# A GNN kernel with two interleaved pipelines: the youngest dense group's stage first on TensorE and ScalarE

## The chip, the cores and the metric

One core of a Trainium2 chip. The metric is the device time of one execution in microseconds; of several executions the median counts.

## What is computed

Two graph layers on 50,000 nodes with 128 features each and 12,500 edges sorted by destination. Cut to what matters:

```python
# layer 0
m     = relu(concat(x[src], x[dst]) @ W_edge + b_edge)
neigh = segment_sum(m, dst)
y     = layernorm(x + relu(((1 + eps) * x + neigh) @ W1 + b1) @ W2 + b2)
# layer 1
h = y
for W, b in ((C1, c1), (C2, c2), (C3, c3)):
    h = relu(segment_sum(((h * deg_out**-.5) @ W)[src], dst) * deg_in**-.5 + b)
out = layernorm(y + h)
```

Most nodes have no incoming edge. For these `neigh` is zero and the last convolution's result is the constant relu(c3), so the whole network is a chain of dense matmuls and two layer norms on the node's own row.

## The kernel before

Two pipelines share the engines.

**Tiles.** The edges lie in T = 98 tiles of 128. Four phases run over them one after the other: `edge`, `conv1`, `conv2`, `conv3`. POOL gathers rows by indirect DMA into `gx`; the matrix `same` (lines 579, 486) sums the rows of one destination.

**Dense groups.** All nodes, treated as if they had no edge, lie in 131 groups of 384 rows (the last has 80). Their rows are overwritten afterwards, by an indirect DMA of POOL (line 816), where a node does have an edge.

**Steps.** `step_list` (line 63) gives 550 steps: per phase 98 steps plus a drain and a gap. Every engine walks the same list in `steps` (line 662). In a step an engine takes first its tile stages, oldest tile first, and then the dense stages due. A second pass over both follows for the stages in SECOND (`var`, `shift`, `var1`, `y`, `norm`). The code is static: each engine's order is fixed, and semaphores do the waiting.

**Stages of a dense group** and the step, counted from its start, in which they are due:

- TensorE: T at 0 (three transposes, line 365, into bank `into`), H at 2 (line 371, into `mid`), O at 4 (lines 381 and 383, into `out`).
- ScalarE: T_out at 1 (line 392, `into` to drT), H_out at 3 (line 397, `mid` to dhT), sd1 at 6 (line 401), sd2 at 8 (line 405), norm at 10 (line 411, three instructions, second pass).
- VectorE: stats1 (line 419) at 5, var1 (line 424) at 5 in the second pass, rsd1 (line 428) at 7, y (lines 433 to 441) at 7 in the second pass, rsd2 (line 445) at 9.
- SP: the store at 11 (line 458) and the loads of `xin` (line 453).

**Starts.** `dense_starts` (line 67): in the drain and gap of each phase a group starts every second step; within conv1 and conv2 there are 26 starts in 98 steps (3 or 4 steps apart), within conv3 8 (12 or 13 apart). So within a drain an even step of TensorE holds O of group m-2, H of m-1 and T of m, and an odd step of ScalarE holds H_out of m-1 and T_out of m; an even one sd2 of m-4 and sd1 of m-3. Within conv1 and conv2 40 steps of TensorE hold O of one group and T of the next.

**Buffers.** drT and dhT have two buffers: T_out of group m and H_out of group m wait until O of m-2 is done (`d_o`). `into` and `mid` are one bank each (dX, dH) until group 81, and `out` alternates between two. From group 81 on, when the tiles no longer use TensorE (the attribute `alone`), `into` and `mid` alternate between two banks and `out` goes around four. T waits until T_out of the group before in its bank is done, O until y of the group before in its bank is done. O of group 0 waits for the degrees (`v_deg`).

Of the kernel before, what the change touches and what calls it, by code (L numbers as in the profile page):

```python
# [23 lines left out]
GROUPS = -(-N // G)  # L24
# [20 lines left out]
SECOND = {"var", "shift", "var1", "y", "norm"}  # L45
# [17 lines left out]
def step_list():  # L63
    return [(q, t) for q in PHASES for t in range(T + DRAIN[q] + GAP[q])]


def dense_starts():

    at, starts = 0, []
    for q, t in step_list():  # L70
        if q == "edge":
            new = t >= T and t % 2 == 0
        elif t >= T:
            new = t % 2 == 0
        else:
            new = (t + 2) * BETWEEN[q] // T != (t + 1) * BETWEEN[q] // T
        if new and len(starts) < GROUPS:
            starts.append(at)
        at += 1
    assert len(starts) == GROUPS  # L80
    return starts
# [8 lines left out]
def build(nc, x, src, dst, W_edge, b_edge, W1, b1, W2, b2, eps, C1, c1, C2, c2, C3, c3, out):  # L90
# [3 lines left out]
    with ctx:  # L94
# [165 lines left out]
        def S(name):  # L260

            if name not in ev:
                ev[name] = sem(name)
            return ev[name]

        def wait(eng, semaphore, value):

            if value > 0:
                eng.wait_ge(semaphore, value)
# [33 lines left out]
        def looks_of(t):  # L303

            return [n for n in range(T) if look_at(n) == t]

        def picks_of(t):

            return [n for n in range(T) if pick_at(n) == t]

        def look_bank(n):

            return look_banks[n % LOOKS][:, 0:P + 2]

        def pick_bank(n):

            return dO[:, n % PICK_STEP * LO:(n % PICK_STEP + 1) * LO]

        def hists_of(t):

            return range(max(0, t * HIST_STEP), min(T, (t + 1) * HIST_STEP))
# [7 lines left out]
        STARTS = dense_starts()  # L329
# [326 lines left out]
        def tile_stage(eng, fns, q, n, stg):  # L656
            if q == "edge":
                fns[0](eng, n, stg)
            else:
                fns[1](eng, int(q[4]), n, stg)  # L660

        def steps(eng, fns, prep=lambda t: None, prep_first=lambda t: None):

            for at, (q, t) in enumerate(step_list()):
                if q == "edge":
                    prep_first(t)
                for second in (False, True):
                    for stg, off in sorted(TILE[q].items(), key=lambda kv: -kv[1]):  # L670
                        if (stg in SECOND) == second and 0 <= t - off < T:
                            tile_stage(eng, fns, q, t - off, stg)
                    if q == "edge" and not second:
                        prep(t)
                    for m, start in enumerate(STARTS):
                        for stg, off in DENSE.items():
                            if start + off == at and (stg in SECOND) == second:
                                fns[2](eng, Group(m), stg)

        block = ctx.enter_context(nc.Block())  # L680
# [361 lines left out]
        @block.scalar  # L1042
        def _(act):
            act.wait_ge(S("v_reach"), 1)

            def prep(t):
                for n in looks_of(t - 1):
                    act.wait_ge(s_look, n + 1)
                    wait(act, s_looked, n - SLOTS + 1)


                    nc.scalar.activation(looked[:, n % SLOTS, 0:P + 1], look_bank(n)[:, 0:P + 1], ACT.Relu,
                                         scale=-float(LO - 1), bias=reach[:, n:n + 1]).then_inc(S("a_looked"), 1)
                if t == T + 5:
                    act.wait_ge(S("v_deg"), 1)
                    nc.scalar.activation(deg[:, :], deg[:, :], ACT.Sqrt)
                    nc.scalar.activation(deg_out[:, :], deg_out[:, :], ACT.Sqrt).then_inc(s_root, 1)

            steps(act, (edge_act, conv_act, dense_act), prep)

        @block.tensor
        def _(pe):
            pe.wait_ge(s_iota, 3)
            pe.wait_ge(s_padded, 1)
            for a in range(3):
                last = nc.tensor.transpose(pX[:, a * T:(a + 1) * T], rows[:, a, :], ident[0:T, 0:T])
            last.then_inc(s_pe, 1)
            pe.wait_ge(S("v_idx"), 1)
            nc.tensor.matmul(pM[:, 0:T], last_row[:, :], cols[:, 1, :], start=True, stop=True)
            nc.tensor.matmul(pM[:, T:2 * T], first_row[:, :], cols[:, 1, :], start=True, stop=True).then_inc(s_pe, 1)  # L1070
            pe.wait_ge(S("v_bias"), 1)
            nc.tensor.matmul(hist[0:T, :], zeros[:, 0:T], zeros[:, :], start=True, stop=False)

            def prep(t):
                if t == 3:
                    pe.wait_ge(s_srt, 80)
                    nc.tensor.transpose(dX[:, 0:T], rows[:, 3, :], ident[0:T, 0:T]).then_inc(s_pe, 1)
                for n in hists_of(t - 1):
                    pe.wait_ge(s_hot, n + 1)
                    for a in range(2):  # L1080
                        last = nc.tensor.matmul(hist[0:T, a * LO:(a + 1) * LO], hot_hi[:, n % HOTS, a * T:(a + 1) * T],
                                                hot_lo[:, n % HOTS, :], start=False, stop=False)
                    last.then_inc(s_hist, 1)
                if t == HIST_END:
                    nc.tensor.matmul(hist[0:T, :], zeros[:, 0:T], zeros[:, :], start=False, stop=True).then_inc(s_pe, 1)
                for n in looks_of(t):
                    i, cs = n // BODY, slice(n % BODY * P, (n % BODY + 1) * P)
                    pe.wait_ge(s_above, i + 1)
                    wait(pe, s_looked, n - LOOKS + 1)
                    nc.tensor.matmul(look_bank(n), above[i % 2][:, cs], step_lo[:, :], start=True, stop=False)  # L1090
                    nc.tensor.matmul(look_bank(n), above[i % 2][:, cs], step_hi[:, :], start=False, stop=True
                                     ).then_inc(s_look, 1)
                for n in picks_of(t):
                    i, cs = n // BODY, slice(n % BODY * P, (n % BODY + 1) * P)
                    pe.wait_ge(s_athi, i + 1)
                    if n == 0:
                        pe.wait_ge(S("v_tab"), 1)
                    wait(pe, s_picked, n - n % PICK_STEP)
                    for h in range(2):
                        for p_ in range(2):  # L1100
                            last = nc.tensor.matmul(pick_bank(n), at_hi[i % 2][:, h, cs],  # L1101
                                                    tab_p[:, p_, h * LO:(h + 1) * LO],
                                                    start=(h == 0 and p_ == 0), stop=(h == 1 and p_ == 1))
                    last.then_inc(S("p_picked"), 1)
                if t == CONST_AT:
                    pe.wait_ge(s_picked, T)
                    pe.wait_ge(s_ci, 1)
                    nc.tensor.matmul(end_bank[:, 0:1], W1e[:, :], b2c[:, :], start=True, stop=True
                                     ).then_inc(S("p_b1d"), 1)
                if t == T:  # L1110
                    pe.wait_ge(S("v_same"), T)
                    pe.wait_ge(s_picked, T)
                    pe.wait_ge(S("v_b1d"), 1)
                    pe.wait_ge(S("v_kc"), 1)
                    nc.tensor.matmul(end_bank[0:T, 0:P], own[:, :], last_row[:, :], start=True, stop=True)
                    nc.tensor.matmul(end_bank[0:T, P:2 * P], own[:, :], first_row[:, :], start=True, stop=True
                                     ).then_inc(s_pe, 1)
                if t == T + 2:
                    pe.wait_ge(S("v_ends"), 1)
                    pe.wait_ge(S("g_runs"), 1)  # L1120
                    for a in range(2):
                        last = nc.tensor.matmul(end_bank[:, 2 * P + a * T:2 * P + (a + 1) * T], ends[:, a, :],
                                                runs[:, a, :], start=True, stop=True)
                    last.then_inc(s_pe, 1)

            steps(pe, (edge_pe, conv_pe, dense_pe), prep)


_INS = ["x", "src", "dst", "L0_gnn_W_edge", "L0_gnn_b_edge", "L0_gnn_W1", "L0_gnn_b1", "L0_gnn_W2", "L0_gnn_b2",
# [19 lines left out]
```

## Time and profile before

| | |
|---|---|
| median of 3 runs | 967.85 us |
| lowest and highest | 962.01 and 967.9 us |
| profiled execution | 965.31 us |
| its span | 963.6 us |
| its mean granted TensorE clock | 0.969 |

The span is the time from the first to the last instruction of the profiled execution; its own time lies 1.7 us above. Where a view says L381, it is line 381 of the kernel before. PE is TensorE's matmuls, PEld its weight loads, DVE VectorE, ACT ScalarE. A matmul in f32 appears as two instructions. "x3 0.97" merges three instructions that overlap at their ends.

### The profile page before, as it was taken

What the parts mean: (1) busy time and instruction counts of PE and PEld (TensorE: products, weight loads), DVE (VectorE), ACT (ScalarE), POOL (GpSimd) and SP (SyncE); (2) the same over time, 40 slices, a digit from 0 to 9 for tenths busy, and PEclk for the clock granted to TensorE, in tenths of its full rate; (3) what the DMA queues carried; (4) which work ended last, traced back from release to release, by engine and by line L of the source; (5) the groups of instructions that cost most, each with busy time, mean ns of one, the idle gap of its engine ahead of it and who ended that gap; (6) DMA issues with size and microseconds to landing.
All of it is one profiled execution on the core that took longest, in us unless ns stands there. A gap on an engine that the chain in (4) does not pass through costs nothing.

```text
span 963.6 us, 23890 instructions
## 1 busy us (share of the span) xinstructions
PE 821.7 (85%) x6260; PEld 723.6 (75%) x6260; DVE 745.8 (77%) x4197; ACT 662.1 (69%) x2096; POOL 578.6 (60%) x605
## 2 busy tenths in 40 slices
PE   0798988989989897899998999998887788888880
PEld 0697987888879796788887898896766676766660
DVE  4898988989889887777776777776998887777771
ACT  0365756666656686888897767666876678887871
POOL 3777655646555600777772777754777777775132
PEclk9999989999999999999999999999899999999995
DMA  3433334444334223566665667765545445555431
GB/s 89 139 116 118 118 100 121 129 120 132 114 123 125 69 81 107 170 190 186 192 201 158 181 190 202 197 186 161 161 138 147 131 133 167 186 179 166 152 113 40
DMA packets 119302, 137.93 MB, mean 143 GB/s; under 512 B 21264, under 2 KB 107501, under 8 KB 119172
## 3 DMA queue, kind: packets, MB, share of 16 engines
q1 hardware_dynamic: 100356, 98.57, 32.7%
q0 software_dynamic: 18816, 37.85, 15.2%
q8 instruction: 55, 0.90, 0.4%
q14 instruction: 75, 0.61, 0.2%
HBM read 79.09 MB, written 57.97 MB: 142 GB/s over the span
## 4 chain that ended last, share of the span: by engine, by line
PE 63%; DVE 20%; ACT 5%; issue 5%; DMA 3%; SPq 1%; POOL 1%; ACTq 0%; DVEq 0%; POOLq 0%
PE bank L381 11%; PE bank L383 9%; PE bank L371 7%; PE bank L589 7%; PE bank L579 5%; PE bank L1101 4%; ACT dhT L397 3%; PE bank L501 3%; PE bank L492 3%; DVE zout L436 2%; PE bank L365 2%; PE bank L588 2%; PE bank L479 2%; DMA gx<-u_dram,idx 2%; DVE dst L419 2%
## 5 line engine op out<-in xcount | busy, mean ns | idle before, releaser
L790 POOL DMA_INDIRECT gx<-in_x,idx x196 | 202.0, 1030 | 120.8 <-DVE res L543 81.2
L790 POOL DMA_INDIRECT gx<-u_dram,idx x196 | 185.0, 944 | 91.1 <-issue 45.0
L381 PE MATMUL bank<-Ix,drT 128*128 128x129 f32 (+1 forms) x784 | 160.2, 286 | 32.7 <-ACT dhT L397 18.0
L381 PEld LDWEIGHTS bank<-Ix,drT 128*128 128x128 f32 (+1 forms) x784 | 118.5, 191 | 50.6 <-ACT dhT L397 46.2
L383 PE MATMUL bank<-W2x,dhT 128*128 128x129 f32 (+1 forms) x784 | 151.9, 275 | 0.0
L419 DVE BATCH_NORM_STATS2 dst<-bank 128x6 f32<-128x128 f32 x392 | 90.7, 287 | 78.8 <-PE bank L383 76.4
L816 POOL DMA_INDIRECT out<-same,idx x98 | 96.4, 983 | 74.8 <-SPq L465 47.3
L790 POOL DMA_INDIRECT gx<-y_dram,idx x98 | 92.5, 944 | 74.9 <-DMA y_dram<-yo 45.3
L411 ACT ACTIVATE zout<-zout,drs 128x128 f32<-128x128 f32 x392 | 126.9, 388 | 0.0
L579 PE MATMUL bank<-same,gx 128*128 128x128 f32 x588 | 118.8, 286 | 6.3 <-DMA gx<-u_dram,idx 6.3
L598 DVE SCALAR_TENSOR_TENSOR aggT<-cont,aggT,bank 128x128 f32<-128x128 bf16 x294 | 99.4, 338 | 27.5 <-PE bank L579 22.4
L383 PEld LDWEIGHTS bank<-W2x,dhT 128*128 128x128 f32 (+1 forms) x784 | 119.2, 192 | 0.0
L397 ACT ACTIVATE dhT<-bank,b1d 128x384 f32<-128x384 f32 x131 | 75.3, 575 | 56.0 <-PE bank L371 55.2
L436 DVE SCALAR_TENSOR_TENSOR zout<-bank,drs,kc 128x128 f32<-128x128 f32 x392 | 112.6, 343 | 0.0
L371 PE MATMUL bank<-drT,W1e 128*128 128x384 f32 (+1 forms) x262 | 106.5, 488 | 0.0
L579 PEld LDWEIGHTS bank<-same,gx 128*128 128x128 f32 x588 | 93.5, 200 | 9.3 <-DMA gx<-u_dram,idx 8.4
L392 ACT ACTIVATE drT<-bank,b2c 128x384 f32<-128x384 f32 x131 | 75.2, 574 | 23.7 <-PE bank L365 23.1
L518 ACT ACTIVATE hT<-bank,b1c 128x256 f32<-128x256 f32 x98 | 46.1, 471 | 65.2 <-PE bank L493 65.1
L527 ACT ACTIVATE yo<-res,shift,rs 128x128 f32<-128x128 f32 x196 | 85.6, 491 | 0.0
L588 PE MATMUL bank<-bsplit,ones 96*128 96x128 bf16 x294 | 66.8, 227 | 19.9 <-DVE aggT L598 15.2
L365 PEld LDWEIGHTS bank<-ident,xin 128*128 128x128 f32 x392 | 49.8, 142 | 22.6 <-issue 13.6
L632 ACT ACTIVATE uo<-bank 128x128 f32<-128x128 f32 x196 | 52.2, 270 | 19.4 <-PE bank L589 11.8
(216 smaller groups left out, 2192.3 us busy)
## 6 DMA issues: line engine op xcount, KB each, us to landing
xin<-in_x SPq DMA_DIRECT2D x130, 192.0 KB, 2.8
out<-zout SPq DMA_DIRECT2D x130, 192.0 KB
y_dram<-yo SPq DMA_DIRECT2D x98, 128.0 KB
u_dram<-uo SPq DMA_DIRECT2D x196, 64.0 KB
dst_bc<-ids_dram SPq DMA_DIRECT2D x7, 896.0 KB
yd<-y_dram SPq DMA_DIRECT2D x98, 64.0 KB
src_bc<-ids_dram SPq DMA_DIRECT2D x7, 686.0 KB
gx<-in_x,idx POOLq DMA_INDIRECT x196
```

Of the source, the lines that this page charges most:

```text
L371: nc.tensor.matmul(g.mid[:, 0:r * w], W1e[:, :], drT[:, b, 0:r * w], start=True, stop=True).then_inc(S("d_h"), 1)
L381: nc.tensor.matmul(g.out[0:w, k * DC:(k + 1) * DC], drT[:, b, k * w:(k + 1) * w], Ix[:, :], start=True, stop=False)
L383: last = nc.tensor.matmul(g.out[0:w, k * DC:(k + 1) * DC], dhT[:, b, k * w:(k + 1) * w], W2x[:, :], start=False, stop=True)
L397: nc.scalar.activation(dhT[:, b, 0:r * w], g.mid[:, 0:r * w], ACT.Relu, bias=b1d[:, 0:1]).then_inc(S("d_h_out"), 1)
L411: last = nc.scalar.activation(row, row, ACT.Identity, scale=drs2[0:w, s, k:k + 1])
L419: last = nc.vector.bn_stats(dst1[0:w, s, k, :], g.out[0:w, k * DC:k * DC + D])
L436: last = nc.vector.scalar_tensor_tensor(zout[0:w, s, k * D:(k + 1) * D], g.out[0:w, k * DC:k * DC + D], drs[0:w, s, k:k + 1], kc[0:w, :], ...
L579: nc.tensor.matmul((pX, pS)[b][:, 0:P], gx[:, n % BODY, 0, :], col(same, n), start=True, stop=True).then_inc(S("c_a"), 1)
L588: nc.tensor.matmul((pM, pH)[b][:, 0:D], ones96[:, :], bsplit[:, 4 + c, :], start=True, stop=False)
L598: nc.vector.scalar_tensor_tensor(aggT[:, b, :], col(cont, n), aggT[:, 1 - b, P - 1:P], (pX, pS)[b][:, 0:P], ALU.mult, ALU.add).then_inc(S( ...
L790: return nc.gpsimd.indirect_dma_start(to, None, table, bass.IndirectOffsetOnAxis(ap=idx[:, column, n:n + 1], axis=0))
L816: nc.gpsimd.indirect_dma_start(out, bass.IndirectOffsetOnAxis(ap=idx[:, O_I, n:n + 1], axis=0), col(same, n), None, bounds_check=N - 1, oo ...
```

## The change

In `steps` the groups due in a step are walked from the youngest to the oldest for TensorE and ScalarE; VectorE and SP keep the oldest first. Tile stages still stand ahead of dense ones, and the second pass behind the first.

```diff
-        def steps(eng, fns, prep=lambda t: None, prep_first=lambda t: None):
+        def steps(eng, fns, prep=lambda t: None, prep_first=lambda t: None, newest_first=False):
...
-                    for m, start in enumerate(STARTS):
+                    for m in reversed(range(GROUPS)) if newest_first else range(GROUPS):
                         for stg, off in DENSE.items():
-                            if start + off == at and (stg in SECOND) == second:
+                            if STARTS[m] + off == at and (stg in SECOND) == second:
                                 fns[2](eng, Group(m), stg)
...
-            steps(act, (edge_act, conv_act, dense_act), prep)
+            steps(act, (edge_act, conv_act, dense_act), prep, newest_first=True)
...
-            steps(pe, (edge_pe, conv_pe, dense_pe), prep)
+            steps(pe, (edge_pe, conv_pe, dense_pe), prep, newest_first=True)
```

## Rows read from the trace of the kernel before

**Rows 1.** The page: busy time of the engines.

```profile
PE 821.7 (85%) x6260; PEld 723.6 (75%) x6260; DVE 745.8 (77%) x4197; ACT 662.1 (69%) x2096; POOL 578.6 (60%) x605
```

**Rows 2.** Chain of waits: T in conv1, then one alone period: start, us, what.

```profile
510.74 0.33 PE bank L365 x3
...
842.56 0.22 PE bank L383 x2
...
843.68 0.66 PE bank L371 x2
...
844.36 0.59 ACT dhT L397
...
845.00 0.49 PE bank L381 x2
```

**Rows 3.** Timeline, 842 to 848 us: start, us, engine, line, idle before and releaser.

```profile
842.07 0.30 PEld L381 LDWEIGHTS bank<-Ix,drT 128*128 128x128 f32 x2 [0.58 <-ACT dhT L397]
...
843.51 0.81 PE L371 MATMUL bank<-drT,W1e 128*128 128x384 f32 x2
843.72 0.69 DVE L419 BATCH_NORM_STATS2 dst<-bank 128x6 f32<-128x128 f32 x3 [0.56 <-PE bank L383]
...
844.84 0.57 ACT L392 ACTIVATE drT<-bank,b2c 128x384 f32<-128x384 f32 x1
...
845.23 0.31 DVE L424 BATCH_NORM_AGGREGATE dmv<-dst 128x2 f32<-128x6 f32 x3
...
845.35 0.30 ACT L405 ACTIVATE dsd<-dvar,epsk 128x3 f32<-128x3 f32 x1
...
845.57 0.30 ACT L401 ACTIVATE dsd<-dmv,epsc 128x3 f32<-128x3 f32 x1
...
845.77 0.97 ACT L411 ACTIVATE zout<-zout,drs 128x128 f32<-128x128 f32 x3
...
847.29 0.58 ACT L397 ACTIVATE dhT<-bank,b1d 128x384 f32<-128x384 f32 x1 [0.54 <-PE bank L371]
```

**Rows 4.** Timeline, 385 to 389 us, single banks; waits of the span: us, times, longest.

```profile
385.06 0.69 DVE L419 BATCH_NORM_STATS2 dst<-bank 128x6 f32<-128x128 f32 x3 [0.93 <-PE bank L383]
...
386.74 0.46 PE L381 MATMUL bank<-Ix,drT 128*128 128x129 f32 x2 [0.74 <-DVE zout L436]
...
388.35 0.69 DVE L419 BATCH_NORM_STATS2 dst<-bank 128x6 f32<-128x128 f32 x3 [0.93 <-PE bank L383]
...
PE bank L381 <- DVE zout L436: 12.3, 17, 0.8
```

**Rows 5.** Timeline, 372 to 379 us, the drain of edge, and its clock by stretches.

```profile
372.68 0.46 PE L381 MATMUL bank<-Ix,drT 128*128 128x129 f32 x2 [2.36 <-DVE deg_out L950]
...
378.48 0.69 DVE L419 BATCH_NORM_STATS2 dst<-bank 128x6 f32<-128x128 f32 x3 [0.25 <-PE bank L383]
...
373.00:378.00 5.00, 4.97 (x27) 3.85 (x26) 3.23 (x18) 3.49 (x12) 0.00 (x0) 0.66 0.22 69
```

**Rows 6.** TensorE's waits, 405 to 515 and 540 to 650 us; timeline 411 to 413.

```profile
PE bank L588 <- ACT uo L632: 0.5, 2, 0.3
...
PE bank L588 <- ACT uo L632: 0.6, 1, 0.6
...
411.61 0.31 DVE L598 SCALAR_TENSOR_TENSOR aggT<-cont,aggT,bank 128x128 f32<-128x128 bf16 x1
...
412.54 0.22 PE L588 MATMUL bank<-bsplit,ones 96*128 96x128 bf16 x1
```

**Rows 7.** Timeline of ScalarE, 444 to 446 us: what follows a norm.

```profile
444.63 0.98 ACT L411 ACTIVATE zout<-zout,drs 128x128 f32<-128x128 f32 x3
445.50 0.27 ACT L632 ACTIVATE uo<-bank 128x128 f32<-128x128 f32 x1
```

**Rows 8.** Stretches: busy PE, PEld, DVE, ACT, POOL, then granted clock, DMA share, GB/s.

```profile
380.00:395.00 15.00, 12.00 (x84) 10.04 (x85) 9.79 (x62) 11.52 (x36) 8.68 (x10) 1.00 0.50 150
750.00:783.00 33.00, 25.49 (x168) 21.41 (x167) 27.90 (x188) 22.20 (x70) 25.07 (x27) 0.90 0.49 134
```

## The prediction

> **What bounds the kernel now.** I read the page's totals first, then the chain of waits, and inside the chain the stretches in which dense groups follow each other every two steps, since a step holds several dense stages only where starts lie close. The totals say TensorE: 821.7 us busy, 85% of the span [rows 1]. A busy share is no proof, so each regime has to be read by the wait that ends last in it. I find four.
>
> *Alone* (groups 81 to 130, 790 to 939 us, the largest part). The chain of one period reads: six O matmuls, the two passes of H, 0.59 us of ScalarE's dhT (H_out), and O again; 845.00 after 842.07, so 2.92 us a group [rows 2, 3]. VectorE stands 0.56 us in it, ScalarE 0.54, and TensorE has nothing to issue for some 0.5 (H from 843.51, 0.66, and T, 0.33, leave off at 844.50) [rows 2, 3]: no engine is full, a loop of latencies sets the pace. T and T_out lie beside it.
>
> *Dense but on single banks* (the drains of edge, conv1, conv2 and the first of conv3). Here O waits for VectorE's y of two groups before, as both use one bank for `out`: stats 385.06, O at 386.74 when y lets go, next stats 388.35, a period of 3.29; the waits list 17 such stops of TensorE, 12.3 us together [rows 4].
>
> *The start of the drain of edge*: O of group 0 waits 2.36 us for the degrees, until 372.68, and TensorE's granted clock is 0.66 from 373 to 378, part of it at 1.2 GHz and the rest at 2.4 [rows 5].
>
> *Convolution with a dense group every 3 or 4 steps*: TensorE's only waits are 0.5 us between 405 and 515 us and 0.6 between 540 and 650 [rows 6].
>
> **The change part by part.** It adds and removes no instruction and moves no DMA: SP, POOL and VectorE keep their orders. Where a step holds stages of several groups, TensorE goes from O, H, T to T, H, O; ScalarE from H_out, T_out to T_out, H_out in one step, and from sd2, sd1 to sd1, sd2 in the next (norm is in the second pass, behind both in either order).
>
> *(a) The alone stretch.* Call 0 the moment at which VectorE and ScalarE see O(m-2) ended; TensorE issued its last matmul 0.20 earlier (H begins to issue at 843.51, stats start at 843.72) [rows 3]. T_out(m) may not write drT before O(m-2) is over, since drT has two buffers. Before, that wait cost nothing, for H_out(m-1) ran first. Now T_out(m) is the first, so the loop has a new shape:
> - T_out(m) at 0 at the earliest. From the start of such an activation to TensorE's start is 0.64 (844.36 to 845.00) [rows 2]. H(m) can start at 0.64; meanwhile TensorE does T(m+1), 0.33 of issue (510.74) [rows 2].
> - H(m) now starts from a standstill. O from a standstill took 1.44 until H issued (842.07 to 843.51), against 6 x 0.22 in the flow, so a standstill adds 0.11. H itself is 0.66. It leaves off at 1.41 [rows 2, 3].
> - H_out(m-1) follows T_out(m) on ScalarE by 0.48 and frees O(m-1) at 1.12, ahead of 1.41. O's six matmuls follow in the flow: 6 x 0.22 = 1.32, and 0.20 until it is seen: 2.93. A standstill's 0.11 has only moved from O to H.
>
> So by TensorE's loop alone the period stays at 2.92 to 2.93: what H_out leaves, T_out takes. But T_out(m) has moved to where norm is still running. ScalarE after O(m) is seen: sd1(m) must wait for var1(m), which ends 1.82 later (845.23 + 0.31, from 843.72) and lets sd1 go at 1.86. Before, sd2 went at 1.63 in the shadow of that wait; now sd2 stands behind sd1, norm starts 0.42 after sd1 instead of 0.20, at 2.27, and three norms occupy ScalarE 0.87 (444.63 to 445.50) [rows 3, 7]. T_out(m+3) starts at 3.14 at the earliest. Before, the next activation was H_out and was wanted 3.57 after (843.72 to 847.29), so the same work had 0.54 of slack. Now it is wanted at 2.92 and comes at 3.14. The late T_out gives O(m+2) seen 2.92 after it. Two periods are thus 3.14 + 2.92 = 6.06, one is 3.03: +0.10 to +0.11 a group. Over 50 groups: **+5.2 us**. Bounds: if the norms let go with no loss or H starts without its 0.11, 6.06 becomes 5.95, a period of 2.97, +2.7; if T_out only starts when the last norm has ended (0.97 for 0.87) and H needs another 0.1, 6.26, a period of 3.13, +10.4.
>
> The Trainium skill bears on the 0.11: "TensorE: Matmul & The Clock Gate", section "Architectural detail: the array is 16× 32×32, not 1× 128×128", says that TensorE's queue can pull weight loads ahead of matmuls in flight. In the trace the load of a stage that waits starts with the wait's end, 842.07, after 0.58 idle [rows 3]. By that rule TensorE's loop would be 2.81 and the term +2.7; by the row it is +5.2.
>
> *(b) Single-bank stretches.* T(m+1) now waits for T_out(m) to free the one bank dX: 0.64 + 0.11 + T 0.33 + H 0.66 = 1.74 until O could issue; y of two groups before lets it go at 1.68 (386.74 after 385.06) [rows 4]. Then 1.32 + 0.20: 3.26 against 3.29. 17 x -0.03 is **-0.5**; the first group of each of four stretches can lose up to 0.4 where y did not yet bind, so -0.5 to +1.1 here. norm's end at 3.14 lies inside 3.26 and costs nothing here.
>
> *(c) Drain of edge.* T(2) and H(1), 0.33 + 0.66, ran behind O(0) and now run while O(0) waits for the degrees. O(0) itself cannot start earlier. The idle piece is cut from 2.36 to about 1.4. Before, the clock was down behind it: O(1) was seen at 378.48, 5.80 after O(0) began, where 0.11 + 1.32 + 0.20 for O(0) and 3.26 by (b) for O(1) make 4.89 [rows 5]. **-0.9**; bounds 0 (clock still falls, and T_out of group 2 now waits for O(0)) and -1.3 (all of T and H, 0.99, saved behind O(0), and 0.3 of slower matmuls inside it).
>
> *(d) Convolution steps.* 40 steps hold O of one group and T of the next. O ends 0.33 later; with it go stats, var1 and aggT (411.61 becomes 411.94, ends 412.25). The matmul that needs this aggT issues at 412.54 [rows 6]: 0.3 of slack is left of 0.6. **0**; bounds -1.1 (TensorE's whole idle time in both convolutions) and +13 (0.33 each time, if the slack were not there).
>
> Sum: 5.2 - 0.5 - 0.9 + 0 = +3.8 on the profiled execution's 965.3 us: 969.1. The three runs' median, 967.85, is 2.5 above that execution, and the lowest run 3.3 below it; I state 970, within 1 us of the sum and between the two bases.
>
> **The rivals.**
> - *A. ScalarE never gets in the way*: if var1 came early enough for norm to end by 2.92, (a) is 0 and the sum is -1.4: 963.9. For it: ScalarE has 0.54 idle a period. Against: sd1 started within 0.04 of var1's end. A halfway form, with weight loads ahead, is +1.3: 966.6.
> - *B. Faster.* Weight loads ahead of waits at H, whose weights W1e are constant, and ScalarE in time: period 2.81, 50 x -0.11 = -5.5, with (b) and (c) 958.4. It decides from the point where norm ends under 2.81 after O; against it stand the 0.58 idle of the load unit and 3.14.
> - *C. VectorE late in the convolutions.* Half of the 0.33 comes through in 40 steps: +6.6, 975.7. For: the slack is halved. Against: TensorE idles 1.1 us in 220 now. It decides once the slack at the step after next is under 0.33.
> - *D. The clock.* TensorE's idle piece in (a) becomes one of some 0.6 to 0.7 us instead of 0.5. At 0.90, the value between 750 and 783 us, the 2.1 us of matmul in each two-period loop grow by 0.23: 50 x 0.12 = +5.8, 974.9 [rows 8]. Against: the clock is 1.00 from 380 to 395, where O's idle pieces are longer, 0.74 by the profile [rows 4, 8].
> - *E. The alone stretch is at its upper bound*, 3.13: 969.1 + 5.2 = 974.3.
>
> **How the numbers follow.** Forecast 0.49; A with its halfway form 0.15; B 0.04; C 0.10; D 0.07; E 0.15. Range 963 to 977: it takes in A, D, E and half of C, and leaves out B and the far end of C, or several at once. Within 1% of 967.85 is 958.2 to 977.5, about what a measurement of this kernel can tell from no change. Faster by over 1%: 0.04. Slower by over 1% takes the far part of C, or two of C, D, E together: 0.16. Within: 0.80.
>
> **What would show it.** In the alone stretch: stats L419 every 3.03 us; H (L371) now waits for ScalarE's L392 and O waits for nothing; L401 ahead of L405; no idle time ahead of L392, or little, as norm ends just before it. 2.92 there means A, 2.81 B, over 3.1 E or D (the granted clock tells which). In the drain of edge T and H stand ahead of O(0) and the clock from 373 to 378 is higher. From 405 to 515 and 540 to 650 TensorE still idles about 1 us together; more, with aggT as releaser, is C.

## The result: about one per cent slower

| | before | after |
|---|---|---|
| median, us | 965.38 (962.01 to 967.90, 4 runs) | 973.79 (973.22 to 976.56, 4 runs) |
| ratio after / before, 95% | | 1.0095 [1.005, 1.014] |
| profiled execution, us | 965.31 | 973.22 |
| its span, us | 963.6 | 971.5 |
| mean granted clock of TensorE | 0.969 | 0.976 |

The change costs 8.4 us by the medians and 7.9 by the profiled executions. That lies inside the range of the forecast and within 1%, but the working had arrived at +3.8 only, and it did so with one step of the wrong sign, as the sections below show.

The page's totals come first, with the span and the instruction count. They answer to [rows 1].

```profile
span 971.5 us, 23890 instructions
PE 818.7 (84%) x6260; PEld 720.5 (74%) x6260; DVE 737.3 (76%) x4197; ACT 658.0 (68%) x2096; POOL 578.0 (59%) x605
```

The work is the same, and no engine is busier than before. All of the 7.9 us is waiting. The page's costliest groups of instructions say who is waited for (the second part after the bar is the idle time just before the group and what ended most of it):

```profile
L371 PE MATMUL bank<-drT,W1e 128*128 128x384 f32 (+1 forms) x262 | 112.1, 509 | 26.6 <-ACT drT L392 21.8
L381 PE MATMUL bank<-Ix,drT 128*128 128x129 f32 (+1 forms) x784 | 153.2, 277 | 5.0 <-DVE zout L436 2.9
L401 ACT ACTIVATE dsd<-dmv,epsc 128x3 f32<-128x3 f32 x131 | 38.8, 296 | 63.4 <-DVE dmv L424 63.2
```

H (L371) is the matmul that waits now, for T_out's drT. O (L381) has nearly stopped waiting for VectorE's y.

**The alone stretch.** The chain of waits of the changed kernel, from 840 to 860 us (start, duration, what), answers to [rows 2]:

```profile
845.92 0.48 DVE dst L419 x2
846.46 0.78 DVE zout L436 x3
...
847.30 0.24 DVE dmv L424 x3
847.56 0.30 ACT dsd L401
847.86 0.19 ACT dsd L405
848.05 0.72 ACT zout L411 x3
848.83 0.57 ACT drT L392
849.45 0.91 PE bank L371 x2
```

Before, the chain was the six O matmuls, H and H_out, all of TensorE and one activation. Now it also runs through VectorE's statistics and y, both square roots and three norms. It takes two periods to come back to O: O's end, VectorE, sd1 (L401), sd2 (L405), norm (L411), T_out (L392), H, O. The timeline shows the same stretch with the idle time before each piece and what ended it (start, duration, engine, line, tiles, [idle <- releaser]), as [rows 3] did:

```profile
842.73 0.69 DVE L419 BATCH_NORM_STATS2 dst<-bank 128x6 f32<-128x128 f32 x3 [0.43 <-PE bank L383]
842.81 0.56 ACT L392 ACTIVATE drT<-bank,b2c 128x384 f32<-128x384 f32 x1
...
843.42 0.91 PE L371 MATMUL bank<-drT,W1e 128*128 128x384 f32 x2 [0.41 <-ACT drT L392]
844.17 0.39 PE L381 MATMUL bank<-Ix,drT 128*128 128x129 f32 x2
...
844.58 0.30 ACT L401 ACTIVATE dsd<-dmv,epsc 128x3 f32<-128x3 f32 x1 [0.75 <-DVE dmv L424]
844.79 0.28 ACT L405 ACTIVATE dsd<-dvar,epsk 128x3 f32<-128x3 f32 x1
844.98 0.97 ACT L411 ACTIVATE zout<-zout,drs 128x128 f32<-128x128 f32 x3
845.71 0.69 DVE L419 BATCH_NORM_STATS2 dst<-bank 128x6 f32<-128x128 f32 x3 [0.37 <-PE bank L383]
845.85 0.56 ACT L392 ACTIVATE drT<-bank,b2c 128x384 f32<-128x384 f32 x1
...
848.75 0.69 DVE L419 BATCH_NORM_STATS2 dst<-bank 128x6 f32<-128x128 f32 x3 [0.44 <-PE bank L383]
```

Statistics start at 842.73, 845.71 and 848.75: periods of 2.98 and 3.04, 6.02 for two, 3.01 for one where it was 2.92. ScalarE's 0.75 of idle time ahead of sd1 stands before the work that T_out waits behind, and T_out at 845.85 follows norm with no idle time.

**Single banks.** The timeline of the drain of edge in the changed kernel, beside [rows 4]:

```profile
378.46 0.69 DVE L419 BATCH_NORM_STATS2 dst<-bank 128x6 f32<-128x128 f32 x3 [0.90 <-PE bank L383]
378.52 0.58 ACT L392 ACTIVATE drT<-bank,b2c 128x384 f32<-128x384 f32 x1 [1.24 <-PE bank L383]
379.00 0.57 ACT L397 ACTIVATE dhT<-bank,b1d 128x384 f32<-128x384 f32 x1
379.25 0.52 PE L365 MATMUL bank<-ident,xin 128*128 128x128 f32 x3 [0.82 <-ACT drT L392]
379.69 0.30 PEld L371 LDWEIGHTS bank<-drT,W1e 128*128 128x128 f32 x2 [0.16 <-issue]
379.72 0.88 PE L371 MATMUL bank<-drT,W1e 128*128 128x384 f32 x2
380.44 0.39 PE L381 MATMUL bank<-Ix,drT 128*128 128x129 f32 x2
381.98 0.69 DVE L419 BATCH_NORM_STATS2 dst<-bank 128x6 f32<-128x128 f32 x3 [0.90 <-PE bank L383]
```

Statistics at 378.46 and 381.98: a period of 3.52, not 3.29 as before and not the 3.26 of the forecast. O no longer waits for y. It waits for H, and H issues at 379.72 although the drT it reads was ready at 379.10. First T stands ahead of it in the queue, from 379.25. What came last is H_out(m-1), 379.00 to 379.57, which has to empty the one bank dH before H(m) may write it: where H_out is early, in the first experiment, H issues 0.35 behind T and not 0.47, and O 0.65 behind H and not 0.72. Here H's weights are loaded 0.12 after H_out's end, the same distance as from the end of T_out (379.10) to the weights of T (379.22).

**Where the 7.9 us lie.** From the starts of the last aggregation of edge (L538), of the first and last aggregation of each convolution (L598) and of the statistics of given groups, in the two timelines:

| stretch | before | after | difference |
|---|---|---|---|
| drain of edge | 26.72 | 26.93 | +0.2 |
| conv1's run | 120.75 | 120.11 | -0.6 |
| drain of conv1 | 20.40 | 22.88 | +2.5 |
| conv2's run | 116.48 | 119.56 | +3.1 |
| drain of conv2 | 20.40 | 22.88 | +2.5 |
| conv3's run | 113.19 | 110.27 | -2.9 |
| to the statistics of group 81 | 12.33 | 14.12 | +1.8 |
| alone, groups 81 to 129 | 140.32 | 144.12 | +3.8 |

The code before the end of edge is not touched, and there the profiled execution of after is 2.8 us shorter (363.81 for 366.65); that is scatter, as the fourteen kernels' profiled executions lie between 362.6 and 366.7 at that point. The end adds 0.5. The rows add up: 10.3 - 2.8 + 0.5 = 8.0. In one line the change costs 3.8 us alone, 7.0 in the four stretches on single banks, 2.4 in the two runs, and 2.9 come back in conv3.

In the drains of conv1 and conv2 the loss is largest at the start. The statistics in the drain of conv1, before and then after:

```profile
516.71 0.69 DVE L419 BATCH_NORM_STATS2 dst<-bank 128x6 f32<-128x128 f32 x3 [0.92 <-PE bank L383]
...
519.64 0.69 DVE L419 BATCH_NORM_STATS2 dst<-bank 128x6 f32<-128x128 f32 x3 [0.83 <-PE bank L383]
```

```profile
514.42 0.69 DVE L419 BATCH_NORM_STATS2 dst<-bank 128x6 f32<-128x128 f32 x3 [0.97 <-PE bank L383]
...
517.93 0.69 DVE L419 BATCH_NORM_STATS2 dst<-bank 128x6 f32<-128x128 f32 x3 [1.83 <-PE bank L383]
```

The group before these two was seen at 513.17 and at 509.90. So the first two intervals grow from 3.54 and 2.92 to 4.52 and 3.51, 1.57 together; the four behind them grow by 0.23 each. The drain of conv2 shows the same intervals.

### The profile page after: what moved, and what is told of

The parts are those of the page before. It is cut to its first block, busy times and chain, and to the rows that moved or that the text cites. A ratio compares the mean times of both kernels' runs of the same rounds, so it can differ in the third digit from the quotient of the medians.

```text
span 971.5 us, 23890 instructions
## 1 busy us (share of the span) xinstructions
PE 818.7 (84%) x6260; PEld 720.5 (74%) x6260; DVE 737.3 (76%) x4197; ACT 658.0 (68%) x2096; POOL 578.0 (59%) x605
## 4 chain that ended last, share of the span: by engine, by line
PE 54%; DVE 24%; ACT 9%; issue 6%; DMA 2%; POOL 1%; SPq 1%; ACTq 0%; DVEq 0%; POOLq 0%
PE bank L381 7%; PE bank L383 7%; PE bank L371 7%; PE bank L589 5%; PE bank L579 4%; ACT zout L411 4%; PE bank L1101 3%; DVE dst L419 3%; DVE zout L436 3%; PE bank L501 3%; PE bank L492 3%; PE bank L365 3%; ACT drT L392 2%; PE bank L588 2%; PE bank L479 2%
## 5 line engine op out<-in xcount | busy, mean ns | idle before, releaser
L381 PE MATMUL bank<-Ix,drT 128*128 128x129 f32 (+1 forms) x784 | 153.2, 277 | 5.0 <-DVE zout L436 2.9
L381 PEld LDWEIGHTS bank<-Ix,drT 128*128 128x128 f32 (+1 forms) x784 | 124.0, 191 | 26.2 <-ACT dhT L397 10.7
L371 PE MATMUL bank<-drT,W1e 128*128 128x384 f32 (+1 forms) x262 | 112.1, 509 | 26.6 <-ACT drT L392 21.8
L411 ACT ACTIVATE zout<-zout,drs 128x128 f32<-128x128 f32 x392 | 126.8, 387 | 0.0
L598 DVE SCALAR_TENSOR_TENSOR aggT<-cont,aggT,bank 128x128 f32<-128x128 bf16 x294 | 99.0, 337 | 20.1 <-PE bank L579 12.5
L392 ACT ACTIVATE drT<-bank,b2c 128x384 f32<-128x384 f32 x131 | 74.4, 568 | 19.8 <-PE bank L383 16.1
L401 ACT ACTIVATE dsd<-dmv,epsc 128x3 f32<-128x3 f32 x131 | 38.8, 296 | 63.4 <-DVE dmv L424 63.2
L365 PE MATMUL bank<-ident,xin 128*128 128x128 f32 x392 | 64.8, 274 | 10.0 <-ACT drT L392 9.9
```

Source lines behind the costliest of these rows:

```text
L365: last = nc.tensor.transpose(g.into[:, k * w:(k + 1) * w], xin[0:w, g.xs, k * D:(k + 1) * D], ident[0:w, 0:w])
L371: nc.tensor.matmul(g.mid[:, 0:r * w], W1e[:, :], drT[:, b, 0:r * w], start=True, stop=True).then_inc(S("d_h"), 1)
L381: nc.tensor.matmul(g.out[0:w, k * DC:(k + 1) * DC], drT[:, b, k * w:(k + 1) * w], Ix[:, :], start=True, stop=False)
L392: nc.scalar.activation(drT[:, b, 0:r * w], g.into[:, 0:r * w], ACT.Identity, bias=b2c[:, 0:1]).then_inc(S("d_xT_out"), 1)
L411: last = nc.scalar.activation(row, row, ACT.Identity, scale=drs2[0:w, s, k:k + 1])
L598: nc.vector.scalar_tensor_tensor(aggT[:, b, :], col(cont, n), aggT[:, 1 - b, P - 1:P], (pX, pS)[b][:, 0:P], ALU.mult, ALU.add).then_inc(S( ...
```

## The experiments

Two questions were open. Why is a period alone 3.01: TensorE's loop through the two buffers of drT, or norm's loop through VectorE and ScalarE? And what makes 3.52 of 3.29 on single banks? Each kernel below was run on the chip beside the kernel before; diffs are against the changed kernel unless said otherwise.

### Each engine's order by itself

```diff
-            steps(act, (edge_act, conv_act, dense_act), prep, newest_first=True)
+            steps(act, (edge_act, conv_act, dense_act), prep)
```

> Youngest first on TensorE alone; ScalarE oldest first as in the kernel before. Theory S (ScalarE's order decides both losses): on single banks H_out(m-1) runs while O(m-2) still does, so the bank dH is free when T_out(m) ends and the wait of H is gone: period 3.3 us against 3.52. In the alone stretch T_out(m) stands behind norm and H_out(m-1): T_out(m+3) starts 2.06 + 0.87 + 0.48 = 3.41 after O(m) is seen, and two periods are 3.41 + 2.92 = 6.33, one 3.17, which is +12 us over 50 groups against before: about 977. Theory P (TensorE's order alone makes the loss, by standing still ahead of H): single banks 3.52 and alone 3.01 as in the changed kernel, about 974.

981.43 us in one execution (before 965.45). Timeline, drain of edge and the period on single banks:

```profile
379.09 0.69 DVE L419 BATCH_NORM_STATS2 dst<-bank 128x6 f32<-128x128 f32 x3 [0.97 <-PE bank L383]
...
379.88 0.52 PE L365 MATMUL bank<-ident,xin 128*128 128x128 f32 x3 [0.82 <-ACT drT L392]
...
380.23 0.81 PE L371 MATMUL bank<-drT,W1e 128*128 128x384 f32 x2
...
382.42 0.69 DVE L419 BATCH_NORM_STATS2 dst<-bank 128x6 f32<-128x128 f32 x3 [0.96 <-PE bank L383]
```

With H_out back ahead of T_out the period is 3.33, and over the whole stretch 3.32, with TensorE's new order left as it is. The same order of TensorE gives 3.52 behind T_out-first and 3.32 behind H_out-first, so H_out's place is what costs 0.20 a period. The drains of conv1 and conv2 gain little by it, 22.64 us each for 22.88, as their first interval grows to 5.27. Alone the same kernel is worse, 3.15 a group, since T_out, which H now needs first, comes behind H_out.

```diff
-            steps(pe, (edge_pe, conv_pe, dense_pe), prep, newest_first=True)
+            steps(pe, (edge_pe, conv_pe, dense_pe), prep)
```

> Youngest first on ScalarE alone; TensorE oldest first. Theory S: T_out(m) waits for T(m), which TensorE does last, and H_out(m-1) stands behind T_out(m), so O(m-1) starts only after H, T, T_out and H_out in a row: 0.66 + 0.33 + 0.20 - 0.20 + 0.48 + 0.64 + 1.44 + 0.20 = 3.75 us a group, in the alone stretch +0.83 over 50 groups, on single banks +0.46 over 17: about 1015. Theory P: ScalarE's order is free, as ScalarE idles 0.54 us a group before: 965 to 967.

1012.7 us in one execution (before 965.45), the slowest of all. Alone:

```profile
843.07 0.69 DVE L419 BATCH_NORM_STATS2 dst<-bank 128x6 f32<-128x128 f32 x3 [1.05 <-PE bank L383]
844.05 0.58 ACT L392 ACTIVATE drT<-bank,b2c 128x384 f32<-128x384 f32 x1 [1.43 <-PE bank L365]
845.15 0.49 PE L381 MATMUL bank<-Ix,drT 128*128 128x129 f32 x2 [1.14 <-ACT dhT L397]
846.79 0.69 DVE L419 BATCH_NORM_STATS2 dst<-bank 128x6 f32<-128x128 f32 x3 [1.05 <-PE bank L383]
```

Here ScalarE first waits for T (L365), which TensorE issues last, and O waits 1.14 for the H_out behind it: 3.72 a group here and on single banks, against the 3.75 expected. So the two engines' orders must fit each other. The change turns both at once and costs 1%; either half costs 1.7% or 4.9%.

### The order of the square roots

```diff
+        def only_sd(at):
+            due = [stg for start in STARTS for stg, off in DENSE.items() if start + off == at]
+            return "sd1" in due and "sd2" in due and "T_out" not in due and "H_out" not in due
-                    for m in reversed(range(GROUPS)) if newest_first else range(GROUPS):
+                    for m in reversed(range(GROUPS)) if newest_first and not (fns[2] is dense_act and only_sd(at)) else range(GROUPS):
```

> The changed kernel, but where ScalarE has sd1 and sd2 and neither T_out nor H_out in a step, sd2 stands first again, so that norm starts some 0.2 us sooner after O. Theory S (norm stands in T_out's way in the alone stretch): two periods shrink from 6.03 to 5.84, one is 2.92 to 2.96, T_out waits for O again; 50 groups save 3 to 4 us, single banks stay at 3.52: 970 to 971. Rival (the alone stretch is slower since H now starts from a standstill, or by the clock): the order of sd1 and sd2 does nothing, 973.8 and 3.01.

972.95 us, ratio 1.0074 [1.0053, 1.0095]. Alone 2.982 a group instead of 3.011. With sd2 back ahead of sd1, norm's loop is 0.18 shorter over two periods (5.84 for 6.02, measured with three buffers below), and yet the period gave up 0.03 only. What is left is TensorE's own loop with T_out in it. The forecast put that loop at 2.93 and the expectation at 2.92 to 2.96; it is 2.98, as the run with norm a step later shows below.

### Where it costs: alone or elsewhere

```diff
# e4_alone_only
-                    for m in reversed(range(GROUPS)) if newest_first else range(GROUPS):
+                    for m in reversed(range(GROUPS)) if newest_first and alone(at - 4) else range(GROUPS):
# e5_rest_only: the same line with "and not alone(at - 4)"
```

> The change made only from step 438 on, that is in the alone stretch; oldest first everywhere before it. Theory S: period 3.01 from 800 us on as in the changed kernel, all before as in the kernel before, so +4 us of the +8.4: 969 to 970. Rival (the alone stretch only passes on what came before it, or its loss hangs on it): the whole +8.4, 974, or nothing, 965.5.

970.54 us, ratio 1.0052 [1.0032, 1.0073]. Alone 3.011 as in the whole change; the drain of conv1 is 20.40 us, as before.

> The change made everywhere but in the alone stretch (step 438 on): the counterpart of the run with the alone stretch alone. Theory S: period 2.92 from 800 us on, 3.52 on single banks before it, each drain of conv1 and conv2 some 3 us longer (T and H now stand ahead of the first O), of which conv3, paced by POOL's gathers, hides part: +3 to +4, about 969. Rival (the two losses are one, carried on): 974 or 965.5.

969.62 us, ratio 1.0044 [1.0017, 1.0072]. Alone 2.923 as before; single banks 3.52, the drain of conv1 22.88 us. The two parts are 0.52% and 0.44%, 0.96% together, and the whole change is 0.95%. They are separate costs, and their intervals overlap. The second part holds the single banks and the runs of conv1 and conv2 together, less what conv3 gives back.

### A third buffer for drT and dhT

```diff
-        drT = sb("drT", [P, 2, G])
-        dhT = sb("dhT", [P, 2, G])
+        drT = sb("drT", [P, 3, G])
+        dhT = sb("dhT", [P, 3, G])
@@ (T, H, O, T_out, H_out: m % 2 becomes m % 3)
-                wait(act, S("d_o"), m - 1)
+                wait(act, S("d_o"), m - 2)
```

> The kernel before (oldest first) with three buffers of drT and dhT instead of two, so that T_out(m) and H_out(m) wait for O(m-3). Theory S: the loop of the alone stretch before is O, H, H_out, O and holds no buffer wait, so nothing moves: period 2.92, 965 to 966. Rival (two buffers are what binds in both orders): period under 2.7, 955 or less.

The kernel before with these lines: 964.11 us, ratio 0.9993 [0.9974, 1.0013], 2.923 a group alone. The old order gains nothing from a third buffer.

> The changed kernel with three buffers of drT and dhT. Theory S: T_out(m) no longer waits for O(m-2), so in the youngest-first order every stage of TensorE has its input a step ahead. What is left is VectorE and ScalarE: var1 1.82 after O, sd1 at 1.86, sd2 at 2.06, rsd2 2.38, rsd1 until 2.63, then the next stats: period 2.6 to 2.65 in the alone stretch, -15 us there, 3.29 (wait for y) on single banks; about 952. Rival (H's standstill or ScalarE's load sets the period): 3.0 stays, 972.

The changed kernel with them: 971.0 us, ratio 1.0066 [1.0046, 1.0086]. Far from the 952 expected. On single banks the period falls back from 3.52 to 3.29, and the drain of conv2 from 22.88 to 20.77 us (20.40 before; its first two intervals are 4.52 and 2.33): T_out no longer waits for O(m-2), H_out behind it is early too, and y binds again. Alone, however, nothing moved: 3.011. The chain of waits, 842 to 852 us:

```profile
844.77 0.23 DVE dmv L424 x3
...
845.23 0.28 ACT dsd L405
845.51 0.88 ACT zout L411 x3
846.39 0.47 ACT drT L392
...
846.91 0.91 PE bank L371 x2
```

Norm's loop (O, VectorE, sd1, sd2, norm, T_out, H, O) does not pass through the buffer of drT at all; T_out merely stands behind norm in ScalarE's queue. My expectation had counted the buffer's wait as the only one. With the third buffer in place, the other loop can be measured by itself:

> As the run before this (youngest first, three buffers), and ScalarE takes sd2 ahead of sd1 where both are due without T_out or H_out. Theory S: rsd2 and rsd1 come 0.3 sooner, TensorE's own issue (1.32 + 0.66 + 0.33 = 2.31) and ScalarE's (some 2.25) are next: period 2.35 to 2.45, -25 us against before in the alone stretch, about 942. Rival (VectorE's order does not bind there): as the run before this.

Three buffers and sd2 ahead of sd1: 965.55 us, ratio 1.0007 [0.9986, 1.0029], 2.918 alone. The expected 942 missed for the same reason, norm's loop still being there, now of 5.84 over two periods. Third buffer and order of the square roots together bring the changed kernel to the time of the one before; either by itself leaves it slower.

### Norm out of T_out's way

```diff
-                            if STARTS[m] + off == at and (stg in SECOND) == second:
+                            if STARTS[m] + off + (stg == "norm" and alone(STARTS[m])) == at and (stg in SECOND) == second:
```

Norm is due one step later in the alone stretch, behind the next T_out and H_out.

> The changed kernel, but in the alone stretch norm is due one step later, so that ScalarE has T_out and H_out ahead of norm and not behind it. The two runs with three buffers showed that the period of 3.01 does not hang on drT: it stayed 3.01, and 2.92 with sd2 first. Theory N (two loops lie close: norm's, 3.12 from O to T_out(m+3) and 2.90 from T_out to the O seen, 6.02 for two periods; and drT's, T_out(m) 0.07 after O(m-2) is seen, 2.98 for one): with norm out of the way drT's loop is left, 2.98: 972. Rival (norm's place does not matter, ScalarE's sum does): 3.01.

973.36 us, ratio 1.0105 [1.0073, 1.0137]; alone 2.982, as expected (2.98), though the median can't tell it from the whole change: 0.03 a group is 1.4 us. Timeline:

```profile
844.71 0.69 DVE L419 BATCH_NORM_STATS2 dst<-bank 128x6 f32<-128x128 f32 x3 [0.35 <-PE bank L383]
844.77 0.58 ACT L392 ACTIVATE drT<-bank,b2c 128x384 f32<-128x384 f32 x1 [0.69 <-PE bank L383]
```

ScalarE has been idle for 0.69 when T_out starts, 0.06 after O's end is seen. Norm is out of the way by a wide margin and the period is 2.98. So 2.98 is the loop through drT's two buffers, and the last 0.03 to 3.01 are norm's. Two ways to remove norm's loop (this one and the square roots) give the same 2.982.

> The changed kernel with three buffers of drT and dhT, and norm one step later in the alone stretch. Theory N: both loops are gone. T_out(m+3) can start 2.25 after O(m) is seen, (2.25 + 2.90) / 2 = 2.58; VectorE holds rsd1 until 2.63 and then the next stats: period 2.6 to 2.65, 48 periods x -0.38 = -18 against the run with three buffers alone (971): 953. Rival (three buffers gain nothing in any order): 971.

Both loops cut, three buffers and norm late: 952.18 us, ratio 0.9885 [0.9854, 0.9915], 2.574 a group alone; 953 had been expected, at 2.6 to 2.65 a group. Only now does the young-first order pay. The old order with three buffers and norm late was not run; its chain before holds neither norm nor a buffer [rows 2], and three buffers alone left it at 2.923.

### The best version, and the convolutions

Oldest first outside the alone stretch; inside it youngest first, sd2 ahead of sd1, norm a step later; three buffers throughout:

```diff
-                    for m in reversed(range(GROUPS)) if newest_first else range(GROUPS):
+                    for m in reversed(range(GROUPS)) if newest_first and alone(at - 4) and not (fns[2] is dense_act and only_sd(at)) else range(GROUPS):
```

> A version meant to beat both: oldest first outside the alone stretch; inside it youngest first, sd2 ahead of sd1, norm one step later, and three buffers of drT and dhT throughout. Theory N: T_out(m+3) at 2.06 after O(m), (2.06 + 2.90) / 2 = 2.48, VectorE 2.37, TensorE's issue 2.31 and ScalarE's 2.2: period 2.45 to 2.55, 48 x -0.42 = -20 against before: 945. Rival: some other resource (the stores and loads, 384 KB a group) holds it at 2.7 or more, 955.

941.6 us (940.22 to 944.12), ratio 0.9772 [0.9748, 0.9797], 2.483 alone, where 945 had been expected. Timeline:

```profile
843.28 0.56 ACT L392 ACTIVATE drT<-bank,b2c 128x384 f32<-128x384 f32 x1
...
843.85 0.69 DVE L419 BATCH_NORM_STATS2 dst<-bank 128x6 f32<-128x128 f32 x3 [0.27 <-PE bank L383]
```

T_out starts 0.57 ahead of the statistics of O: it no longer stands behind the end of O at all.

```diff
-                    for m in reversed(range(GROUPS)) if newest_first else range(GROUPS):
+                    for m in reversed(range(GROUPS)) if newest_first and q in ("conv1", "conv2") and t < T else range(GROUPS):
```

> Youngest first only within the 98 steps each of conv1 and conv2, oldest first in all drains and in the alone stretch. Theory V (T ahead of O makes O 0.33 later in 40 steps, VectorE's aggT later, and TensorE waits for it at some): conv2's run takes some 2 us more as in the changed kernel (106 against 104 us), conv1's nothing that can be told: 967. Rival (conv2's longer run comes from the drain ahead of it): 104 us, 965.5.

Youngest first in the runs of conv1 and conv2 alone: 967.8 us, ratio 1.0028 [1.001, 1.0045]. A small loss where step (d) had zero. The waits of three kernels in conv2's run (what waits, for whom, us in all, times, longest); first before, 550 to 648 us:

```profile
PEld bank L588 <- DVE aggT L598: 0.8, 1, 0.8
```

then the changed kernel, 548 to 653 us:

```profile
PEld bank L588 <- DVE aggT L598: 4.5, 17, 1.0
```

and youngest first in the runs alone, 550 to 648 us:

```profile
PEld bank L588 <- DVE aggT L598: 4.4, 15, 1.3
PE bank L588 <- ACT uo L632: 4.4, 6, 2.1
```

One wait for aggT became 15 to 17, of some 0.3 us each, in both kernels that take the youngest first there. In this last kernel one stall of 2.1 us on ScalarE's uo stands beside them; it was seen in one execution, the slowest of ten, and I can't say what part of the 0.28% it is.

The lengths of conv2's run, from first to last aggregation, separate the kernels by TensorE's order. The five that keep the oldest first on TensorE there (before, ScalarE's order alone, the alone stretch only, three buffers in the old order, the best version) take 115.86 to 117.48 us; the eight others without this stall take 118.66 to 119.69, and this kernel 121.80. So TensorE's order makes the loss in conv2. The expectation's 104 and 106 count from the eleventh aggregation of conv2; counted so, this kernel takes 108.4. Conv1's run is 120.85 here and 120.75 before, as expected.

## Why the forecast held, and where it did not

**(a) The alone stretch: right mechanism, both loops, size a little large.** The page's order of events is as forecast: H waits for L392 and O for nothing, L401 ahead of L405, T_out behind norm with no idle time, 6.02 over two periods for 6.06. The stretch lost 3.8 us where +5.2 was written. What was off is the term for TensorE's own loop. The step took 2.92 to 2.93 ("what H_out leaves, T_out takes"), so that norm's loop should make all of the 0.10. By the two runs that take norm out, TensorE's loop is 2.98 and norm's adds 0.03. Laid against the timeline above, the loop's terms are 0.08 from O seen ended until T_out (842.73 to 842.81) where I had put 0 (0.06 in the kernel with norm a step later); 0.61 until H issues for 0.64; 0.75 for H (843.42 to 844.17) for 0.77; and 1.54 for O until it is seen (to 845.71) for 1.52. They make 2.98 for 2.93, and the start of T_out is what was forgotten. And norm's loop came out 0.04 shorter than 3.14 + 2.92, T_out(m+3) being 3.12 behind O and O's end 2.90 behind T_out.

The standstill of H was priced by the row at +0.11, and the Trainium skill's rule ("TensorE: Matmul & The Clock Gate", "Architectural detail: the array is 16× 32×32, not 1× 128×128"), as the prediction applied it, would have had its weights loaded ahead. The trace kept to the row: the load of H starts at 843.42 together with its matmul (timeline above), after 0.64 of idle time, and the waits of the changed kernel between 810 and 910 us show the load unit idle until drT is there.

```profile
PEld bank L371 <- ACT drT L392: 22.8, 34, 0.7
```

The load unit waits 34 times for drT, 0.67 each, though H's weights W1e are constant.

**(b) The single banks: the step that failed.** It listed what T(m+1) waits for ("T(m+1) now waits for T_out(m) to free the one bank dX", 1.74 against y's 1.68) and left out what H(m) waits for: H_out(m-1), which frees the one bank dH, and which the change has moved behind T_out(m). The right sum on the same scale is 1.26 until H's matmul, 0.72 for H and 1.54 for O until it is seen: 3.52, +0.23 a group where -0.03 was written. With H_out early, in the kernel with ScalarE's old order, the forecast's own path measures 1.79 for 1.74 and 3.33 for 3.26. So H_out in H's way makes 0.20 of the 0.23; that it comes late through drT's two buffers fits the 3.29 of the kernel with three.

The start of a drain was mis-sized too, and by more. At most 0.4 was allowed for the first group of each stretch. In the drains of conv1 and conv2 the first two intervals grew by 1.57 together, since T and H, 0.99 together, stood ahead of an O that did not yet wait for y, and the next interval already had the long period; the start of conv3's drain cost 1.8. With three buffers the first interval is still 4.52 but the second is 2.33, and the three starts cost 0.4, 0.4 and 0.1: the allowance would have held, had the two buffers of drT and dhT not bound. In all the four stretches lose 7.0 us, some 5 of them at these starts, for a term of -0.5 (with the -0.9 of (c)).

**(c) The drain of edge: right, then eaten by (b).** T and H run while O(0) waits for the degrees. The stop is 0.89, the clock stays up:

```profile
369.82 0.46 PE L381 MATMUL bank<-Ix,drT 128*128 128x129 f32 x2 [0.89 <-DVE deg_out L950]
```

The window over the same five microseconds as in [rows 5] (O(0) starts 2.86 earlier here; the last section has the row of the whole drain; stretch, length, busy time of PE, PEld, DVE, ACT, POOL, granted clock, DMA share, GB/s):

```profile
373.00:378.00 5.00, 4.18 (x29) 3.37 (x28) 3.29 (x18) 3.54 (x10) 0.00 (x0) 1.00 0.45 146
```

1.00 where it was 0.66. Counted from the last aggregation of edge, O(1) is seen 0.69 earlier, for the 0.9 written. The four groups behind it give back 0.23 each, and the drain ends at +0.2.

**(d) The runs of the convolutions: zero was too little.** Conv2's run lost 3.1 us and conv1's none (-0.6), although both now show 17 waits for aggT. Rival C had the mechanism, VectorE's aggT late for TensorE, and had priced it at +6.6 in both runs; the two together lost 2.4, all of it in conv2. Why conv1 has the waits without the loss was not settled.

**What hid part of it.** The drain of conv2 and conv3's run are together 133.6 us before, 133.2 after, 133.9 with TensorE's order alone, 133.4 with the change outside the alone stretch only and 134.0 with three buffers in the old order; over all fourteen kernels they are between 133.2 and 134.7. Whatever the drain loses, the run behind it gains: something with a schedule of its own sets conv3's end. The gathers of POOL fit this (in conv3 the first comes 2.1 later after the change and the last aggregation 1.8 later), but no run took them away, so that part is argued, not shown. Without this cover the time would be some 2.9 us longer, 977, the upper end of the range. That 970 lies so near 973.79 is in part luck: (a) was 1.4 too large, (b) and (c) 8.4 too small, (d) 2.4 too small, and conv3 gave back 2.9 and the scatter ahead of edge's end 2.8 that no term stood for.

**The rivals.** A and B are out by 3.01 a group alone where they need 2.92 and 2.81. E is out, as it needs 3.13. D is out: the granted clock is 1.00 from 800 to 940 us, as it is before from 800 to 935. C holds in part. The loss that none of them named is the one on single banks.

## What to carry to other kernels

When the order inside a step of a static queue is turned, write down for every stage what frees the thing it writes, not only what makes the thing it reads, and walk each such wait through the queue it now stands in; here the single banks made the largest term, 7.0 us, through one left-out bank (dH) and through drain starts that cost 1.6 each where 0.4 was allowed. A loop can come back after two periods and run through an engine that idles 0.75 us in each 3.01, and two loops of nearly equal length hide each other: a third buffer alone gained nothing in the alone stretch, norm moved alone gained 0.03 a group, and both together 0.44. Change the order only where it pays: with buffers, square roots and norm seen to, the young-first order in the alone stretch brings 2.3%, and the same order with none of this costs 0.4% outside that stretch, single banks and convolutions together.

## What the runs showed of the hardware

- The release from the end of an activation to TensorE's load takes 0.12 us on single banks (379.57 to 379.69, 379.10 to 379.22) and 0.05 in the alone stretch (843.37 to 843.42). ScalarE's start lags VectorE's by 0.06 to 0.08 behind the same matmul (378.46 and 378.52, 842.73 and 842.81). That is small, but it stands in each pass of a loop of 2.98.
- After the change TensorE's granted clock is 1.00 over the whole drain of edge, in which its stop ahead of O(0) is 0.89; before, it was 0.66 in the five microseconds behind a stop of 2.36 [rows 5]. The fall does not follow that stop every time. Of the six profiled executions with a stop of 2.36 five show 0.66 or 0.67 in a window of five microseconds behind it, and the best version shows 1.00; the eight with stops of 0.52 to 0.90 all show 1.00. The mean over the span, 0.969 and 0.976 here, tells nothing of the change: other executions of the kernel before lie between 0.970 and 0.983. The row over the drain (columns as above):

```profile
362.00:395.00 33.00, 25.80 (x169) 20.44 (x169) 22.88 (x138) 24.70 (x74) 11.88 (x13) 1.00 0.40 124
```

- Loads of weights that were ready did not pass a wait that stood ahead of them: H's constant W1e in the changed kernel (843.42, 0.64 idle), and O's drT before (842.07, 0.58 idle, for dhT [rows 3]).
